# Scores per head as 32x32 products in two attentions, with queries stored as projected and the turned probabilities copied by one engine

## The chip, the core and the metric

The kernel runs on one core of a Trainium2 chip. The engines are TensorE (PE; its weight loads stand in the profile as PEld), VectorE (DVE), ScalarE (ACT), GpSimd (POOL) and SyncE (SP), which issues the transfers. Each engine works through its own list of instructions in order, and semaphores order the engines among each other. The metric is the device time of one execution, in microseconds.

## What is computed

The reference is a small model of six layers, each added to its input, on x of 32 batches x 32 positions x 512. Layers 2 and 4 are the "narrow" attentions: 16 heads of 32 dimensions each, 32 queries against 32 keys in each batch. In layer 4 the keys and values come from a context.

```python
def _L0_attn_ref(x, Wqkv, bqkv, Wo, bo):          # layer 2
    kqv = (x @ Wqkv + bqkv).reshape(b, s, 3, NUM_HEADS, HEAD_SIZE)
    scores = jnp.einsum('bsnh,btnh->bnst', k, q) / math.sqrt(HEAD_SIZE)
    scores = jnp.triu(scores) + -10000.0 * jnp.tril(ones, k=-1)
    attn = jax.nn.softmax(scores, axis=2)
    out = jnp.einsum('bnkq,bknh->bqnh', attn, v)
    return out.reshape(b, s, NUM_HEADS * HEAD_SIZE) @ Wo + bo
def _L1_xattn_ref(q, latent_kv, Wq, Wkv_expand, Wout):   # layer 4
    qp = q @ Wq.T
    k, v = jnp.split(latent_kv @ Wkv_expand.T, 2, axis=-1)
    scores = jnp.einsum('bhqd,bhkd->bhqk', qh, kh) * inv_sqrt_d
    attn = jax.nn.softmax(jnp.where(causal, scores, jnp.finfo(scores.dtype).min), axis=-1)
    out = jnp.einsum('bhqk,bhkd->bhqd', attn, vh)
    return out.transpose(0, 2, 1, 3).reshape(b, sq, H) @ Wout.T
x = x + _L0_attn_ref(_layernorm(x, axis=-1), ...)
x = x + _L1_xattn_ref(_layernorm(x, axis=-1), ctx_512, ...)
```

## The kernel before

The 1024 positions lie in X as 8 tiles of 128 (a tile is 4 batches). The layers follow one another in blocks; every engine reaches the end of a block before the next begins. A narrow attention (names `sa_` for layer 2, `xa_` for layer 4) has two blocks.

**Projections** (`narrow_projections`). The layer norm comes first: DVE works out the statistics of all tiles in a row of tiny steps (L182 to L195), then normalises a tile at a time into HN (L201). PE turns it (L256), ACT copies it to HT (L265), and DVE stores the rounding rest HT_low (L222). In `xa_` PE also makes half a chunk of keys behind each tile (L1223), which needs the context `xa_lat` from memory. Then each of the 4 chunks of 128 query features is made in two halves of 512 columns, 12 products each (L138 to L140), into two PSUM banks in turn; a bank is free again when ACT has copied it out. The weights are cast by ACT (L1269) and their rest is taken by DVE (L1313). The queries go into BIG as one block-diagonal matrix per batch and chunk: POOL clears all of BIG first (L1211, 4 times 128x4096), and ACT copies each half in four pieces of 32 partitions (L1299, L1301), one per head. In `sa_` keys and values follow in the same way.

**Attend** (`narrow_attend`, `softmax_parts`). For each tile t:

- PE: scores (L1387), 16 products of 128x128 stationary, block-diagonal queries with 32 moving key columns.
- DVE: `before_exp` (L1092 to L1101: scale, mask, maximum, subtract); ACT: exp (L1105); DVE: `after_exp` (L1110 to L1114: sum, reciprocal, multiply).
- PE: turn (L1122, 4 products); then the turned probabilities are spread to `probsT`, block-diagonal over the 4 batches: two pieces by ACT (L1142), two by DVE (L1129).
- PE: values (L1398, 16 products of 32 output partitions); ACT copies (L1429), DVE takes the rest (L1443).
- PE: output (12 products, L138 to L140); DVE adds it to X (L1450) and takes the statistics of the next norm (L170).

`steps` writes these out by hand, tile t+2 ahead of tile t, so each engine has one fixed list. In the first attend block of `sa_` POOL also adds the output bias `sa_bo` to X (L1377).

Of the kernel before, what the change touches and what calls it, by code (L numbers as in the profile page):

```python
# [7 lines left out]
ALU = mybir.AluOpType  # L8
# [6 lines left out]
P = 128  # L15
# [61 lines left out]
def build(nc, dram, out):  # L77
    ctx = ExitStack()
    with ctx:
# [970 lines left out]

        def softmax_parts(name, stack, scale, mask, multiply):

# [96 lines left out]
            def values_ready(pe, t):  # L1149
                pe.wait_ge(spread_a, t + 1)  # L1150
                pe.wait_ge(spread_v, t + 1)

# [11 lines left out]
        def narrow_projections(name, use, cross, qd, kT, v):  # L1164

# [3 lines left out]
            with stack:  # L1169
# [16 lines left out]
                wv_high_done, wv_low_done = sem(name + "_wv_high"), sem(name + "_wv_low")  # L1186
                q_clear = sem(name + "_q_clear")
                proj_done = sem(name + "_proj")
# [76 lines left out]
                def _(act):  # L1265
# [20 lines left out]
                    for m in range(CHUNKS):  # L1286
                        for j in range(2):
                            if m >= DC:
                                continue
                            if j == 0:  # L1290
                                act.wait_ge(q_clear, m + 1)
                            n = 2 * m + j
                            act.wait_ge(proj_done, n + 1)
                            for h in range(GH):
                                lo = h * HD
                                dst = qd[lo:lo + HD, m, j * B // 2:(j + 1) * B // 2, h * S:(h + 1) * S]
                                src = PS[lo:lo + HD, PROJ_RING[n % 2], :].rearrange("p (b s) -> p b s", s=S)
                                if cross:
                                    last = act.activation(dst, src, ACT.Copy)  # L1299
                                else:  # L1300
                                    last = act.activation(dst, src, ACT.Identity, bias=bqk[lo:lo + HD, m:m + 1])  # L1301
                            last.then_inc(q_copied, 1)
# [40 lines left out]

        def narrow_attend(name, scale, mask, multiply, cross, qd, kT, v):

            stack = ExitStack()
            HD = D // H
            with stack:
# [4 lines left out]
                wo_low = sb(name + "_wo_low", [P, DC, D], F32R, stack=stack)  # L1353
                bo = None if cross else sb(name + "_bo", [P, D], stack=stack)
                o_in, bo_in = sem(name + "_o_in"), sem(name + "_bo_in")
# [3 lines left out]
                bias_done = sem(name + "_bias")  # L1359
                sm = softmax_parts(name, stack, scale, mask, multiply)  # L1360
                PV_BANK, OUT_BANK = (4, 5), (6, 7)
                block = stack.enter_context(nc.Block())

                @block.sync
                def _(sp):
                    sp.dma_start(wo_raw[:, :, :], dram["wo1x" if cross else "wo0a"]).then_inc(o_in, 16)
                    if not cross:
                        sp.dma_start(bo[:, :], dram["bo0"]).then_inc(bo_in, 16)

                @block.gpsimd  # L1370
                def _(pool):
                    sm["clear"](pool)
                    if not cross:

                        pool.wait_ge(bo_in, 16)
                        for t in range(NT):
                            pool.tensor_tensor(X[:, t, :], X[:, t, :], bo[:, :], ALU.add).then_inc(bias_done, 1)  # L1377

                @block.tensor
                def _(pe):  # L1380
                    def score(t):
                        if t >= 2:
                            pe.wait_ge(sm["comp_done"], t - 1)
                        for b in range(t * BPT, (t + 1) * BPT):
                            for c in range(DC):
                                at = c * P + b % BPT * S
                                last = pe.matmul(PS[:, SCORE_BANK[t % 2], at:at + S], qd[:, c, b, :],  # L1387
                                                 kT[:, c, b * S:(b + 1) * S], start=True, stop=True)
                        last.then_inc(sm["score_done"], 1)
# [24 lines left out]

                    steps((2, score), (0, value), (-1, output), (1, lambda t: sm["turn"](pe, t)))

# [15 lines left out]

                @block.vector
                def _(dve):
# [11 lines left out]
                    def residual(t):  # L1446
# [5 lines left out]
                        if t:  # L1452
                            tile_stats(dve, t - 1, added)

                    steps((1, lambda t: sm["after_exp"](dve, t)), (2, lambda t: sm["before_exp"](dve, t)),
                          (0, low), (-1, residual), (1, lambda t: sm["spread_vector"](dve, t)))
                    tile_stats(dve, NT - 1, added)

        def narrow_attention(name, use, scale, mask, multiply, cross):

            stack = ExitStack()
            with stack:

                qd = BIG[:, :].rearrange("p (c b k) -> p c b k", c=DC, b=B)
                kT = sb(name + "_kT", [P, DC, TOK], stack=stack)
                v = sb(name + "_v", [P, NT, D], stack=stack)
                narrow_projections(name, use, cross, qd, kT, v)
                narrow_attend(name, scale, mask, multiply, cross, qd, kT, v)

# [153 lines left out]
        def wide_attend(kT, v, wo, o_in):  # L1623

            stack = ExitStack()
            with stack:
                sm = softmax_parts("wa", stack, float(1.0 / np.sqrt(np.float32(HD1))), 2, False)
                o_done, o_copied = sem("wa_o_done"), sem("wa_o_copied")
# [399 lines left out]
```

## Time and profile before

| | us |
|---|---|
| median of 3 runs (1454.99 to 1462.31) | 1461.63 |
| the profiled execution | 1460.48 |
| its span, first to last instruction | 1458.7 |
| `sa_` projections | 532.4 to 627.4 |
| `sa_` attend | 627.4 to 720.95 |
| `xa_` projections | 902.3 to 961.7 |
| `xa_` attend | 961.7 to 1052.2 |

PE is busy for 86% of the span, DVE for 67%, ACT for 47%, POOL for 31%; the granted TensorE clock is 0.896 of full speed on average. The two narrow attentions take 338 us of the span. The blocks end one after the other, so time saved inside one of these four blocks moves everything behind it forward.

### The profile page before, as it was taken

How to read it: one execution, taken by the hardware profiler on the slowest of the kernel's cores; microseconds unless marked ns; L12 is line 12 of the kernel's file. 1: busy time of each engine (PE TensorE's matmuls, PEld its weight loads, DVE VectorE, ACT ScalarE, POOL GpSimd, SP SyncE). 2: the span in 40 equal slices, each digit the busy share in tenths (PEclk: the TensorE clock that was granted, in tenths of full speed). 3: DMA queues.
4: the chain of work that ended last, by engine and by line, in shares of the span. 5: the costliest groups of instructions: out<-in, count | busy, mean ns of one | idle time of the engine just before them, and what ended most of it. 6: DMA issues, size and time to landing. Idle time of an engine off the chain costs nothing. (4 is left out here: it accounts for less than half of the span.)

```text
span 1458.7 us, 17164 instructions
## 1 busy us (share of the span) xinstructions
PE 1247.9 (86%) x6258; PEld 938.0 (64%) x6274; DVE 976.6 (67%) x1567; ACT 687.6 (47%) x1198; POOL 451.9 (31%) x348
## 2 busy tenths in 40 slices
PE   5999998799999958999571265899699999899799
PEld 4666654588867846898430143578578887578555
DVE  6777786599974753358669996447676535567566
ACT  3565564688873517122165331632255513555273
POOL 1565555677830030040054762100035520000000
PEclk9999999899999988968886577877889997999899
DMA  4333431324323620010230001000111110046301
GB/s 165 126 119 118 131 103 40 82 70 123 83 71 118 245 94 0 1 37 1 72 137 0 0 1 58 1 30 1 37 47 48 44 31 14 0 173 245 116 1 58
DMA packets 64051, 103.69 MB, mean 71 GB/s; under 512 B 22400, under 2 KB 43232, under 8 KB 58848
## 3 DMA queue, kind: packets, MB, share of 16 engines
q1 hardware_dynamic: 63968, 102.59, 21.3%
q8 instruction: 51, 0.84, 0.2%
q14 instruction: 32, 0.26, 0.1%
HBM read 92.07 MB, written 10.50 MB: 70 GB/s over the span
## 5 line engine op out<-in xcount | busy, mean ns | idle before, releaser
L583 POOL TENSOR_TENSOR roped<-roped,turned 128x512 f32<-128x512 f32 x96 | 125.8, 1326 | 98.5 <-DVE turned L549 98.5
L1795 PE MATMUL PS<-ident,BIG 128*128 128x128 f32 x256 | 39.5, 321 | 72.9 <-DVE BIG L241 71.7
L256 PE MATMUL PS<-ident,HN 128*128 128x128 f32 x192 | 40.3, 355 | 69.8 <-DVE HN L201 49.6
L1795 PEld LDWEIGHTS PS<-ident,BIG 128*128 128x128 f32 x256 | 35.7, 167 | 78.2 <-issue 56.0
L256 PEld LDWEIGHTS PS<-ident,HN 128*128 128x128 f32 x192 | 29.9, 183 | 85.7 <-DVE HN L201 44.2
L549 DVE TENSOR_TENSOR roped<-PS,rope_q_sb 128x512 f32<-128x512 f32 x96 | 65.6, 683 | 16.6 <-ACT turned L489 12.6
L1211 POOL MEMSET BIG<- 128x4096 f32 x8 | 28.4, 3590 | 142.7 <-POOLq L860 110.1
L1873 ACT ACTIVATE f_hq<-PS,negm 128x512 bf16<-128x512 f32 x64 | 40.3, 690 | 67.8 <-PE PS L1795 67.7
L1782 PE MATMUL PS<-f_w,f_xq 128*128 128x512 bf16 x248 | 61.0, 400 | 10.2 <-ACT f_xq L267 9.4
L819 DVE TENSOR_REDUCE nmax<-PS 128x1 f32<-128x257 f32 x128 | 54.4, 425 | 20.9 <-PE PS L719 20.0
L1883 POOL TENSOR_TENSOR BIG<-BIG,f_b 128x2048 f32<-128x2048 f32 x8 | 37.6, 4735 | 99.0 <-DMA f_beta<-in_beta 98.4
L719 PE MATMUL PS<-kT,BIG 128*128 128x257 f32 x256 | 62.7, 389 | 2.5 <-ACT kT L783 2.5
L138 PE MATMUL PS<-wa_HT,wa_wqk 128*128 128x512 f32 x160 | 63.2, 395 | 1.6 <-DVE wa_HT_low L222 1.6
L768 ACT ACTIVATE PS<-PS,nmax 128x257 f32<-128x257 f32 x128 | 57.2, 447 | 12.8 <-DVE nmax L819 12.8
L139 PE MATMUL PS<-wa_HT_low,wa_wqk 128*128 128x512 f32 x160 | 62.8, 393 | 0.0
L140 PE MATMUL PS<-wa_HT,wa_wqk_low 128*128 128x512 f32 x160 | 62.8, 392 | 0.0
L1805 PE MATMUL PS<-f_w,f_hq 128*128 128x512 bf16 x248 | 59.2, 394 | 0.4
L1587 POOL TENSOR_TENSOR BIG<-BIG,wa_turned 128x512 f32<-128x512 f32 x32 | 46.7, 1458 | 39.6 <-DVE wa_turned L1609 39.6
L719 PEld LDWEIGHTS PS<-kT,BIG 128*128 128x128 f32 x256 | 49.3, 194 | 11.1 <-ACT kT L783 2.7
L952 PE MATMUL PS<-wa_out_w,wa_out_part 128*128 128x512 f32 x128 | 51.0, 398 | 5.8 <-DVE wa_out_part_low L989 5.4
L201 DVE TENSOR_SCALAR HN<-X,meanvar,rstd 128x512 f32<-128x512 f32 x48 | 38.0, 801 | 23.7 <-PE PS L256 23.5
L138 PE MATMUL PS<-HT,wq 128*128 128x512 f32 x128 | 52.2, 408 | 1.6 <-DVE HT_low L222 1.6
(279 smaller groups left out, 3746.6 us busy)
## 6 DMA issues: line engine op xcount, KB each, us to landing
raw<-in_ffw SPq DMA_DIRECT2D x16, 1024.0 KB, 4.9
xo_raw<-in_ffw SPq DMA_DIRECT2D x8, 1024.0 KB, 5.7
f_w<-ternary SPq DMA_DIRECT2D x4, 2048.0 KB, 10.6
wa_out_raw<-in_ffw SPq DMA_DIRECT2D x8, 1024.0 KB, 5.6
wa_raw<-in_wqk SPq DMA_DIRECT2D x20, 256.0 KB, 2.6
wq_raw<-in_wq SPq DMA_DIRECT2D x16, 256.0 KB, 2.6
kv<-in_ctx SPq DMA_DIRECT2D x32, 128.0 KB, 2.7
kt<-in_ctx SPq DMA_DIRECT2D x64, 64.0 KB, 2.6
```

What stands on the lines that cost most here:

```text
L138: pe.matmul(psum, w, x, start=(n == 0), stop=False)
L139: pe.matmul(psum, w, x_low, start=False, stop=False)
L140: ins = pe.matmul(psum, w_low, x, start=False, stop=(n == last))
L256: last = pe.transpose(PS[:, banks[t % 2], c * P:(c + 1) * P], HN[:, t % 2, c * P:(c + 1) * P], ident[:, :])
L549: return dve.tensor_tensor(by_batch(dst), by_batch(src), table(k, m), ALU.mult)
L583: added = pool.tensor_tensor(roped[:, h % 2, m, cols], roped[:, h % 2, m, cols], turned[:, m, cols], ALU.add)
L719: pe.matmul(PS[:, g, 0:L], by_batch[:, b, g * P:(g + 1) * P], kT[:, b % 2, 0:L], start=True, stop=True).then_inc(score_done, 1)
L768: act.activation(PS[:, g, 0:L], PS[:, g, 0:L], ACT.Exp, bias=nmax[:, b % 2, g:g + 1], accum_out=rsum[:, b % 2, g:g + 1]).then_inc(exp_done, 1)
L819: dve.tensor_reduce(nmax[:, b % 2, g:g + 1], PS[:, g, 0:L], AX_X, ALU.max, negate=True).then_inc(max_done, 1)
L1782: last = pe.matmul(up_banks(n)[:, f * 512:(f + 1) * 512], xq[:, d, t * P:(t + 1) * P], w1[:, d, at:at + 512], start=(d == 0), stop=(d == D ...
L1795: last = pe.transpose(PS[:, f, c * P:(c + 1) * P], hid[:, t, k * P:(k + 1) * P], ident[:, :])
L1805: last = pe.matmul(PS[:, DOWN_BANKS[t % 2], :], hq[:, t % 2, k, :], w2[:, k, :], start=(k == 0), stop=(k == FC - 1))
```

## The change

- The queries stay in BIG as they are projected, 4 chunks of 128 x 1024 columns. The clearing of BIG by POOL goes, and each half is copied by ACT in one instruction of 128 partitions.
- A score product is now made per head: 32 rows of the array by 32 columns, the four heads of a chunk on the diagonal of the array. A tile takes 64 products of 32x32 stationary with 32 moving columns, where it took 16.
- In the narrow attentions ACT copies all four pieces of the turned probabilities (`shared` is False); the wide attention keeps its two and two.
- In `narrow_attend` the steps are written as value, output, turn, score on PE, copy, spread, exp on ACT, and the cast of `wo` stands ahead of exp(1).
- The output bias is loaded in the projections and added to X there by POOL, after the last tile is normalised.

```diff
-                    pe.wait_ge(spread_v, t - 1)
+                    if shared:
+                        pe.wait_ge(spread_v, t - 1)
...
-                spread(t, (0, 1), lambda o, i: act.activation(o, i, ACT.Copy)).then_inc(spread_a, 1)
+                spread(t, (0, 1) if shared else range(BPT), lambda o, i: act.activation(o, i, ACT.Copy)
+                       ).then_inc(spread_a, 1)
...
-            for n in range(-2, NT + 1):
+            for n in range(-3, NT + 1):
...
-                @block.gpsimd
-                def _(pool):
-                    for c in range(DC):
-                        pool.memset(qd[:, c].rearrange("p b k -> p (b k)"), 0.0).then_inc(q_clear, 1)
+                        sp.dma_start(bo[:, :], dram["bo0"]).then_inc(bo_in, 16)
+
+                if not cross:
+                    @block.gpsimd
+                    def _(pool):
+                        pool.wait_ge(bo_in, 16)
+                        for t in range(NT):
+                            pool.wait_ge(ln_norm, use * NT + NT)
+                            pool.tensor_tensor(X[:, t, :], X[:, t, :], bo[:, :], ALU.add).then_inc(bias_done, 1)
...
-                            for h in range(GH):
-                                lo = h * HD
-                                dst = qd[lo:lo + HD, m, j * B // 2:(j + 1) * B // 2, h * S:(h + 1) * S]
-                                src = PS[lo:lo + HD, PROJ_RING[n % 2], :].rearrange("p (b s) -> p b s", s=S)
+                            dst, src = q[:, m, j * HALF:(j + 1) * HALF], PS[:, PROJ_RING[n % 2], :]
...
-                                last = pe.matmul(PS[:, SCORE_BANK[t % 2], at:at + S], qd[:, c, b, :],
-                                                 kT[:, c, b * S:(b + 1) * S], start=True, stop=True)
+                                for h in range(GH):
+                                    rows = slice(h * HD, (h + 1) * HD)
+                                    last = pe.matmul(PS[h * S:(h + 1) * S, SCORE_BANK[t % 2], at:at + S],
+                                                     q[rows, c, b * S:(b + 1) * S], kT[rows, c, b * S:(b + 1) * S],
+                                                     start=True, stop=True)
...
-                    steps((2, score), (0, value), (-1, output), (1, lambda t: sm["turn"](pe, t)))
+                    steps((0, value), (-1, output), (1, lambda t: sm["turn"](pe, t)), (3, score))
...
-                        if t == 0:
-                            act.wait_ge(o_in, 16)
-                            act.activation(wo[:, :, :], wo_raw[:, :, :], ACT.Copy).then_inc(wo_high_done, 1)
...
-                    steps((2, lambda t: sm["exp"](act, t)), (0, copy), (1, lambda t: sm["spread_scalar"](act, t)))
+                    steps((0, copy), (1, lambda t: sm["spread_scalar"](act, t)), (2, exp))
...
-                          (0, low), (-1, residual), (1, lambda t: sm["spread_vector"](dve, t)))
+                          (0, low), (-1, residual))
```

On PE the order of the steps is the same as before. At the start of `sa_` attend, before (BIG holds the queries, `sa_kT` the keys, `sa_comp` the probabilities):

```order
L1387 MATMUL PS<-sa_kT,BIG 128x32 x32
L1122 MATMUL PS<-ident,sa_comp 128x128 x4
L1387 MATMUL PS<-sa_kT,BIG 128x32 x16
L1398 MATMUL PS<-sa_probsT,sa_v 32x128 x16
L1122 MATMUL PS<-ident,sa_comp 128x128 x4
L1387 MATMUL PS<-sa_kT,BIG 128x32 x16
```

And now, at the same place on PE:

```order
L1381 MATMUL PS<-sa_kT,BIG 32x32 x128
L1123 MATMUL PS<-ident,sa_comp 128x128 x4
L1381 MATMUL PS<-sa_kT,BIG 32x32 x64
L1393 MATMUL PS<-sa_probsT,sa_v 32x128 x16
L1123 MATMUL PS<-ident,sa_comp 128x128 x4
L1381 MATMUL PS<-sa_kT,BIG 32x32 x64
```

Only the count and the shape of the score products have changed there. On ACT, in the same block, before:

```order
L1105 ACTIVATE sa_comp<-sa_comp 128x512 x2
L1142 ACTIVATE sa_probsT<-PS 32x16x32 x2
L1105 ACTIVATE sa_comp<-sa_comp 128x512
L1425 ACTIVATE sa_wo<-sa_wo_raw 128x2048
L1429 ACTIVATE sa_aT<-PS 128x512
L1142 ACTIVATE sa_probsT<-PS 32x16x32 x2
```

And now on ACT:

```order
L1105 ACTIVATE sa_comp<-sa_comp 128x512
L1143 ACTIVATE sa_probsT<-PS 32x16x32 x4
L1426 ACTIVATE sa_wo<-sa_wo_raw 128x2048
L1105 ACTIVATE sa_comp<-sa_comp 128x512
L1421 ACTIVATE sa_aT<-PS 128x512
L1143 ACTIVATE sa_probsT<-PS 32x16x32 x4
```

The spread has four pieces, the exp of the tile after next comes behind the spread, and the cast of `sa_wo` comes ahead of the first value product. On POOL, from the end of layer 1 into `sa_`, as a difference:

```order
-L1211 MEMSET BIG 128x4096 x4
-L1169 UNCONDITIONAL_BRANCH
-L1370 UNCONDITIONAL_BRANCH
+L1213 UNCONDITIONAL_BRANCH
+L1218 TENSOR_TENSOR X<-X,sa_bo 128x512 x8
+L1172 UNCONDITIONAL_BRANCH
+L1367 UNCONDITIONAL_BRANCH
```

The four memsets of BIG leave the start of the projections, and the eight bias additions come into them.

## Rows read from the trace of the kernel before

**Rows 1.** Stretches from:to (us): length, busy us of each engine, granted clock.

```profile
627.40:720.95 93.55, 83.83 (x640) 74.86 (x640) 65.71 (x97) 21.95 (x34) 15.67 (x10) 0.76 0.04 15
...
627.40:659.30 31.90, 31.54 (x200) 30.57 (x200) 20.78 (x28) 7.80 (x10) 15.67 (x10) 0.52 0.12 42
```

**Rows 2.** Timeline, start of sa_: start us, us, engine, line, operation, count, idle before.

```profile
532.43 14.19 POOL L1211 MEMSET BIG<- 128x4096 f32 x4 [110.12 <-POOLq L860]
...
533.15 2.82 DVE L184 TENSOR_SCALAR veps<-meanvar 128x8 f32<-128x8 f32 x1
...
539.68 7.67 DVE L201 TENSOR_SCALAR HN<-X,meanvar,rstd 128x512 f32<-128x512 f32 x3
547.27 0.68 DVE L222 TENSOR_TENSOR sa_HT_low<-PS,sa_HT 128x512 fp32r<-128x512 f32 x1
```

**Rows 3.** Timeline of DVE, start of the wide attention (its block starts at 1052.2).

```profile
1052.95 0.17 DVE L184 TENSOR_SCALAR veps<-meanvar 128x8 f32<-128x8 f32 x1
...
1054.82 1.00 DVE L201 TENSOR_SCALAR HN<-X,meanvar,rstd 128x512 f32<-128x512 f32 x2
...
1057.20 0.69 DVE L222 TENSOR_TENSOR wa_HT_low<-PS,wa_HT 128x512 fp32r<-128x512 f32 x1
```

**Rows 4.** Transfers (KB each, us from issue to landing), and first PE work needing them.

```profile
sa_wqkv<-in_wqkv SPq DMA_DIRECT2D x1, 3072.0 KB, 10.1
...
553.75 0.77 PE L138 MATMUL PS<-sa_HT,sa_w 128*128 128x512 f32 x1 [0.50 <-ACT sa_w L1269]
...
xa_lat<-in_lat SPq DMA_DIRECT2D x1, 512.0 KB, 4.4
...
914.07 1.92 PE L1223 MATMUL PS<-xa_lat,xa_wkv 128*128 128x512 f32 x2
```

**Rows 5.** Timeline, query and key products of sa_: PE, ACT and DVE.

```profile
560.77 0.50 PE L138 MATMUL PS<-sa_HT,sa_w 128*128 128x512 f32 x1 [1.57 <-DVE sa_HT_low L222]
...
567.27 5.54 ACT L1301 ACTIVATE BIG<-PS,sa_bqk 32x512 f32<-32x512 f32 x8
...
582.64 0.47 PE L138 MATMUL PS<-sa_HT,sa_w 128*128 128x512 f32 x1 [0.49 <-ACT BIG L1301]
...
601.99 0.75 DVE L1328 TENSOR_SCALAR sa_kT<-PS,sa_bqk 128x512 f32<-128x512 f32 x1 [1.97 <-PE PS L140]
```

**Rows 6.** Timeline of PE in the attend blocks (x32: two records per fp32 product).

```profile
640.74 6.88 PE L1387 MATMUL PS<-sa_kT,BIG 128*128 128x32 f32 x32
647.54 1.94 PE L1398 MATMUL PS<-sa_probsT,sa_v 128*32 128x128 f32 x32
...
664.32 3.66 PE L1387 MATMUL PS<-sa_kT,BIG 128*128 128x32 f32 x32
667.91 1.08 PE L1398 MATMUL PS<-sa_probsT,sa_v 128*32 128x128 f32 x32
671.77 0.60 PE L1122 MATMUL PS<-ident,sa_comp 128*128 128x128 f32 x4
672.21 3.66 PE L1387 MATMUL PS<-sa_kT,BIG 128*128 128x32 f32 x32
...
712.01 1.08 PE L1398 MATMUL PS<-sa_probsT,sa_v 128*32 128x128 f32 x32 [2.42 <-issue]
...
981.60 1.94 PE L1398 MATMUL PS<-xa_probsT,xa_v 128*32 128x128 f32 x32
...
1043.29 1.08 PE L1398 MATMUL PS<-xa_probsT,xa_v 128*32 128x128 f32 x32 [2.42 <-issue]
```

**Rows 7.** One line's records: ns min/median/max, first and last start, forms.

```profile
L1398 PE MATMUL PS<-sa_probsT,sa_v x256: 269/297/423, 647.5 to 712.8; 128*32 128x128 f32 x128
```

**Rows 8.** Timeline, softmax of the first xa_ tile on DVE; ACT's spread, two pieces.

```profile
967.30 0.69 DVE L1092 SCALAR_TENSOR_TENSOR xa_comp<-PS,masks 128x512 f32<-128x512 f32 x1 [5.88 <-PE PS L1387]
...
971.15 0.69 DVE L1114 TENSOR_TENSOR xa_comp<-xa_comp,xa_inv 128x512 f32<-128x512 f32 x1
...
691.89 1.19 ACT L1142 ACTIVATE sa_probsT<-PS 32x512 f32<-32x512 f32 x2 [1.21 <-PE PS L1122]
```

More of the change, by code:

```diff
@@ L1049, in build, with softmax_parts @@
         SCORE_BANK, TURN_BANK = (0, 1), (2, 3)
-        def softmax_parts(name, stack, scale, mask, multiply):
+        def softmax_parts(name, stack, scale, mask, multiply, shared):
             comp = sb(name + "_comp", [P, 3, G * P], stack=stack)
@@ L1150, in values_ready @@
                 pe.wait_ge(spread_a, t + 1)
-                pe.wait_ge(spread_v, t + 1)
+                if shared:
+                    pe.wait_ge(spread_v, t + 1)
             return dict(clear=clear, begin=begin, before_exp=before_exp, exp=exp, after_exp=after_exp, turn=turn,
@@ L1162, in steps, with narrow_projections @@
                         part(n + ahead)
-        def narrow_projections(name, use, cross, qd, kT, v):
+        def narrow_projections(name, use, cross, q, kT, v, bo, bias_done):
             stack = ExitStack()
@@ L1186, in narrow_projections @@
                 wv_high_done, wv_low_done = sem(name + "_wv_high"), sem(name + "_wv_low")
-                q_clear = sem(name + "_q_clear")
+                bo_in = sem(name + "_bo_in")
                 proj_done = sem(name + "_proj")
@@ L1289, in _ @@
                                 continue
-                            if j == 0:
-                                act.wait_ge(q_clear, m + 1)
                             n = 2 * m + j
                             act.wait_ge(proj_done, n + 1)
-                            for h in range(GH):
-                                lo = h * HD
-                                dst = qd[lo:lo + HD, m, j * B // 2:(j + 1) * B // 2, h * S:(h + 1) * S]
-                                src = PS[lo:lo + HD, PROJ_RING[n % 2], :].rearrange("p (b s) -> p b s", s=S)
[L1298 to L1302, printed above, removed]
+                            dst, src = q[:, m, j * HALF:(j + 1) * HALF], PS[:, PROJ_RING[n % 2], :]
+                            if cross:
+                                act.activation(dst, src, ACT.Copy).then_inc(q_copied, 1)
+                            else:
+                                act.activation(dst, src, ACT.Identity, bias=bqk[:, m:m + 1]).then_inc(q_copied, 1)
                         if m + 2 < CHUNKS:
@@ L1342, in _, with narrow_attend @@
                                               ).then_inc(v_copied, 1)
-        def narrow_attend(name, scale, mask, multiply, cross, qd, kT, v):
+        def narrow_attend(name, scale, mask, multiply, cross, q, kT, v, bias_done):
             stack = ExitStack()
@@ L1353, in narrow_attend @@
                 wo_low = sb(name + "_wo_low", [P, DC, D], F32R, stack=stack)
-                bo = None if cross else sb(name + "_bo", [P, D], stack=stack)
-                o_in, bo_in = sem(name + "_o_in"), sem(name + "_bo_in")
+                o_in = sem(name + "_o_in")
                 wo_high_done, wo_low_done = sem(name + "_wo_high"), sem(name + "_wo_low")
@@ L1358, in narrow_attend @@
                 out_done, added = sem(name + "_out"), sem(name + "_added")
-                bias_done = sem(name + "_bias")
-                sm = softmax_parts(name, stack, scale, mask, multiply)
+                sm = softmax_parts(name, stack, scale, mask, multiply, False)
                 PV_BANK, OUT_BANK = (4, 5), (6, 7)
@@ L1366, in _ @@
                     sp.dma_start(wo_raw[:, :, :], dram["wo1x" if cross else "wo0a"]).then_inc(o_in, 16)
-                    if not cross:
-                        sp.dma_start(bo[:, :], dram["bo0"]).then_inc(bo_in, 16)
                 @block.gpsimd
@@ L1372, in _ @@
                     sm["clear"](pool)
[L1373 to L1377, printed above, removed]
                 @block.tensor
@@ L1429, in copy, with exp @@
                         act.activation(aT[:, t % 2, :, :], contexts(t), ACT.Copy).then_inc(a_copied, 1)
-                    steps((2, lambda t: sm["exp"](act, t)), (0, copy), (1, lambda t: sm["spread_scalar"](act, t)))
+                    def exp(t):
+                        if t == 1:
+                            act.wait_ge(o_in, 16)
+                            act.activation(wo[:, :, :], wo_raw[:, :, :], ACT.Copy).then_inc(wo_high_done, 1)
+                        sm["exp"](act, t)
+                    steps((0, copy), (1, lambda t: sm["spread_scalar"](act, t)), (2, exp))
                 @block.vector
@@ L1462, in narrow_attention @@
             with stack:
-                qd = BIG[:, :].rearrange("p (c b k) -> p c b k", c=DC, b=B)
+                q = BIG[:, 0:DC * TOK].rearrange("p (c n) -> p c n", c=DC)
+                bo = None if cross else sb(name + "_bo", [P, D], stack=stack)
+                bias_done = sem(name + "_bias")
                 kT = sb(name + "_kT", [P, DC, TOK], stack=stack)
                 v = sb(name + "_v", [P, NT, D], stack=stack)
-                narrow_projections(name, use, cross, qd, kT, v)
-                narrow_attend(name, scale, mask, multiply, cross, qd, kT, v)
+                narrow_projections(name, use, cross, q, kT, v, bo, bias_done)
+                narrow_attend(name, scale, mask, multiply, cross, q, kT, v, bias_done)
         qT = BIG[:, :].rearrange("p (g b k) -> p g b k", g=G, b=B)
@@ L1626, in wide_attend @@
             with stack:
-                sm = softmax_parts("wa", stack, float(1.0 / np.sqrt(np.float32(HD1))), 2, False)
+                sm = softmax_parts("wa", stack, float(1.0 / np.sqrt(np.float32(HD1))), 2, False, True)
                 o_done, o_copied = sem("wa_o_done"), sem("wa_o_copied")
```

## The prediction

> **What bounds the kernel now.** I read the stretches by stage first, then the timeline inside each stage. In the attend block PE is busy for 83.83 of 93.55 us, at a mean granted clock of 0.76; in its first 31.90 us the clock is 0.52, that is 1.2 GHz nearly throughout, although PE is busy for 31.54 of them [rows 1]. All that PE does there until its last microsecond is scores, turns and values. One score step takes 6.88 us at the low clock and 3.66 at 2.4 GHz [rows 6]. So attend is bound by PE, and scores are its largest step.
>
> The start of each projections block is bound by something else. POOL clears BIG for 14.19 us. Beside it, DVE's tiny step L184 takes 2.82 us, and three normalisations take 7.67 us; the first HT_low starts at 547.27, 14.9 us after the block [rows 2]. In the wide attention, with nothing on POOL, the same steps take 0.17 us and 1.00 us for two, and the same HT_low comes at 1057.20, 5.0 us after its block starts at 1052.2 [rows 3]. I read this as DVE being held by the memset, since lines, shapes and operands are the same. The `xa_` block has the same four memsets and the same long steps.
>
> **The change part by part.** The sum is made against the profiled execution, 1460.5 us, which is 1.1 us below the median of the three runs.
>
> *1. The memsets go, layer norm of `sa_`.* By DVE alone the norm comes 14.9 - 5.0 = 9.9 us sooner. What is late next is the weight transfer: `sa_wqkv`, issued at the block's start (532.4), lands 10.1 us later, at 542.5; the cast on ACT and the rest on DVE follow, 0.6 and 0.7 us, so the first product can start at about 543.9 where it started at 553.75 [rows 4]. The bias `sa_bo` (256 KB beside 3072) now shares that queue, a twelfth of 10.1 us at most, 0.8; I take half of it. Gain 9.8 - 0.4 = 9.4 us.
>
> *2. The same in `xa_`.* Here the keys need `xa_lat`, landing 4.4 us after its issue, so at about 907 in a block that starts at 902.3; the first key product ran at 914.07 [rows 4]. That is 7.0 us at least. DVE alone would give 9.9. The transfer is late only for the first tile, while two more normalisations were held before, so I take a little more than its bound, 7.7.
>
> *3. Query copies.* ACT's four pieces per half cost 5.54 us for eight [rows 5], 2.77 a half, and with the weight cast (0.63 per two halves) ACT is slower than PE's 2.72 us a half, which is what one key copy and DVE's wait for the next half make, 0.75 + 1.97. PE needed 582.64 - 560.77 = 21.87 us for seven halves, where 7 x 2.72 = 19.04 [rows 5]. One copy of 128x512 costs about what one piece did (0.69), so PE sets the pace: gain 2.8 us. In `xa_` only 4 chunks exist and its pieces carry no bias; between nothing and half of 2.8, I take 0.5.
>
> *4. The bias moved.* Eight POOL additions run after the last normalisation, so beside products, when DVE only splits weights a chunk ahead. Cover: 5.4 us of products per chunk; nobody waits for POOL before the first residual. Cost 0; if a split ran twice as long, still under that cover.
>
> *5. A score step.* It has 64 fp32 products, so 128 records of load and product, where 32 took 3.58 us to the next step. The nearest row is the value step, whose stationary also has 32 columns: 32 records in 1.08 us at 2.4 GHz, 1.94 at 1.2 [rows 6]. Taking off the last record's own 0.27 and 0.42 us, the shortest and the longest of that line [rows 7], a record comes each 0.81/31 = 26 ns or 1.52/31 = 49 ns. By that a score step costs 128 x 26 = 3.3 us or 128 x 49 = 6.3 us. The value step streams 128 columns, a score record 32: if streaming paces the values, scores can go at up to a quarter, but the issue of the pairs need not. At full clock I take 3.3 us. At the low clock I take 38 ns, halfway between the two spacings, 4.8 us, keeping 3.3 and 6.3 as ends.
>
> The Trainium skill ("TensorEngine Tiling (Array Packing)", Instruction Overhead) says each matmul has about 60 cycles of overhead, so that one with a single moving column lasts as long as one with 60, and warns against taking the tiling factor from a dimension that is already small. It speaks against this change, which makes four times as many products of 32 columns. By it a step would cost 128 x 25 ns, an estimate of 3.2 us at 2.4 GHz: the same sum as by the row, and the row's 26 ns does not contradict it.
>
> *6. Start of attend, to the first value.* Before: 647.54 - 627.4 = 20.1 us [rows 1, 6]. After, PE has three scores and a turn in front of it, 3 x 4.8 + 0.9 = 15.3 us (a turn takes 672.21 - 671.77 = 0.44 us at full clock); the other path is one score, the softmax (967.30 to 971.84, 4.6 us, 5.3 with the second mask step of `sa_`), a turn, and ACT's four pieces, twice 1.19 [rows 8]: 4.8 + 5.3 + 1.2 + 2.4 = 13.7 plus semaphores. So 15.3, gain 4.8 in `sa_`, 4.6 in `xa_`. The ends 3.3 and 6.3 give 12.5 and 19.8 us.
>
> *7. From first value to last.* Before: 712.01 - 647.54 = 64.5 us and 1043.29 - 981.60 = 61.7, seven periods [rows 6]. At full clock a period is 672.21 - 664.32 = 7.9 us, all PE. Seven are 55.2, so 9.3 and 6.5 us come from low-clock stretches and waits. After, PE needs 7.9 - 3.6 + 3.3 = 7.6 in the five periods that hold a score. The last two hold none; there PE waits for ACT's spread: turn, 2.4 us of pieces, value and output, 7.0. Sum 52.0. A period wholly at the low clock was score 6.9, value 1.9, output 5.4 (twice the 2.72 of 12 products) and turn 0.9, 15.1 (excess 7.2), and is 13.0 after (excess 5.4), so I scale the excess by 5.4/7.2 to 7.0 and 4.9 us. Result 59.0 and 56.9: gains 5.5 and 4.8 us.
>
> DVE loses 1.40 us of copies per tile and needs some 6.7 us a period, ACT 3.6; both hide behind PE. In its list the exp of t+2 stands behind the spread of t+1, so a late turn delays it; DVE asks for that exp a period later, hence 0.
>
> Sum: 9.4 + 7.7 + 2.8 + 0.5 + 4.8 + 4.6 + 5.5 + 4.8 = 40.1 us. 1460.5 - 40.1 = **1420 us**.
>
> **The rivals.**
>
> *A. The diagonal tiles run side by side.* Load and product of 32 columns would then cost a quarter of the value's spacing times two, 13 ns (27 at the low clock): scores 1.7 and 3.4 us. Start of attend 12.6 and 11.9; periods are bound by ACT's spread at 7.0, 49 us, with the excess halved, 4.8 and 3.4. Gains 7.5 + 8.0 + 10.7 + 9.3 = 35.5 in place of 19.7: 1405 us. For: neighbouring records use different rows and columns. Against: the value's four column tiles already differ and still come 26 ns apart. The Trainium skill ("TensorE: Matmul & The Clock Gate", Packing small matmuls) has tiles of different rows and columns overlap with about 4 ns between starts; no row here has different rows.
>
> *B. A pair costs twice the value's spacing*, since loads and products in separate rows do not overlap: 52 ns at either clock, 6.7 us. Start of attend 3 x 6.7 + 0.9 = 21.0, five periods 11.0, two 7.0, and 0.55 of the excess: 74.1 and 72.6. Loss 0.9 + 1.1 + 9.6 + 10.9 = 22.5, against 20.4 from parts 1 to 3: 1463 us. Against: load and product together take 26 ns in the values. Halfway, 38 ns at either clock, gives about 1433.
>
> *C. Slower: the clock stays low in the loop.* Less of the array works in a score step, and the granted clock stayed at 0.52 while PE ran only scores, turns and values [rows 1]. If all periods run at 1.2 GHz, five cost 13.0 and two 10.9, 86.8 us: loss 22.3 + 25.1, less 9.4 and 20.4: 1478 us. It decides from a mean period of about 11.1 us, three quarters of it at the low clock. Against: the output's 12 products of 512 columns, behind which scores ran at 3.66 us again [rows 6], are unchanged and take a larger share of a period.
>
> *D. The long DVE steps have another cause than the memset.* Parts 1 and 2 vanish: 1437 us. Against: [rows 3].
>
> **How the numbers follow.** My case 0.62, A 0.14, B and the halfway price 0.11, C 0.06, D 0.07. My case alone spans 1411 to 1433 (scores at 3.3 or 6.3 us at the low clock). Down to A's upper side and up to D's time, 1402 to 1438, about 2 in 10 are left out: B, C and the outer half of A and D. This kernel's measurement can tell about 0.5% from no change, so faster is below 1454.3, slower above 1468.9. Faster: my case, A, D and half of B, 0.88; same, the rest of B, 0.06; slower, C, 0.06.
>
> **What would show it.** In the changed profile L184 should take 0.17 us in all blocks and the first `sa_` product start 11 to 12 us after its block; PE's gaps behind query copies should be gone; the score group should have 128 records in 3.3 us at 2.4 GHz and start to first value should be near 15 us; the period near 7.6 us with a clock near 0.85. A long L184, a score group over 5 us at full clock, or a clock near 0.5 behind the first outputs would each prove a step wrong.

## The result, and the profile after

The changed kernel takes 1398.46 us (median of 4 runs, 1397.12 to 1400.11), the one before 1458.31 (4 runs beside it, 1453.66 to 1462.31): a ratio of 0.9591, 95% interval 0.9554 to 0.9629. The forecast was 1420 us, 1402 to 1438. The direction was right, and the time lies 3.5 us below the range.

By stages of the two profiled executions (spans 1458.7 and 1398.2 us; each stage runs from the first transfer that SP issues for it to the first of the next):

| stage | before | after | gain | forecast |
|---|---|---|---|---|
| `sa_` projections | 95.00 | 83.35 | 11.65 | 12.2 |
| `sa_` attend | 93.53 | 70.56 | 22.97 | 10.3 |
| layer between | 181.40 | 179.42 | 2.0 | 0 |
| `xa_` projections | 59.35 | 50.40 | 8.95 | 8.2 |
| `xa_` attend | 90.52 | 73.87 | 16.65 | 9.4 |
| all the rest | 938.9 | 940.6 | -1.7 | 0 |

So the projections went by the forecast, and the two attend blocks gave twice theirs. First the projections: DVE, POOL and PE at the start of `sa_` after the change, to be held against [rows 2, 4] (start us, us, engine, line, operation, count, idle before).

```profile
535.06 0.17 DVE L184 TENSOR_SCALAR veps<-meanvar 128x8 f32<-128x8 f32 x1
...
536.93 1.00 DVE L201 TENSOR_SCALAR HN<-X,meanvar,rstd 128x512 f32<-128x512 f32 x2
...
539.31 0.69 DVE L222 TENSOR_TENSOR sa_HT_low<-PS,sa_HT 128x512 fp32r<-128x512 f32 x1
...
545.95 0.77 PE L138 MATMUL PS<-sa_HT,sa_w 128*128 128x512 f32 x1 [1.06 <-ACT sa_w L1276]
...
548.11 9.98 POOL L1218 TENSOR_TENSOR X<-X,sa_bo 128x512 f32<-128x512 f32 x8 [123.89 <-DVE HN L201]
...
872.82 2.08 PE L1230 MATMUL PS<-xa_lat,xa_wkv 128*128 128x512 f32 x2 [1.21 <-DMA xa_lat<-in_lat]
```

L184 is back at 0.17 us, the first HT_low comes 5.0 us after its block starts at 534.34, and the first product 11.6 us after it, where it was 21.3. What is late now is the weights' cast, and in `xa_` (block at 867.67) the transfer, as forecast; there the first key product comes 6.6 us sooner than before. The bias on POOL has no one waiting.

Now PE in the attend block, against [rows 6].

```profile
617.75 1.92 PE L1381 MATMUL PS<-sa_kT,BIG 32*32 32x32 f32 x203 [1.05 <-PEq L1172]
624.32 0.96 PE L1381 MATMUL PS<-sa_kT,BIG 32*32 32x32 f32 x53 [4.66 <-issue]
...
628.98 1.94 PE L1393 MATMUL PS<-sa_probsT,sa_v 128*32 128x128 f32 x32
...
634.10 1.93 PE L1381 MATMUL PS<-sa_kT,BIG 32*32 32x32 f32 x128
...
648.45 0.60 PE L1123 MATMUL PS<-ident,sa_comp 128*128 128x128 f32 x4
648.98 1.29 PE L1381 MATMUL PS<-sa_kT,BIG 32*32 32x32 f32 x128
651.52 1.08 PE L1393 MATMUL PS<-sa_probsT,sa_v 128*32 128x128 f32 x32 [1.26 <-ACT sa_probsT L1143]
652.54 0.50 PE L138 MATMUL PS<-sa_wo,sa_aT 128*128 128x512 f32 x1
...
658.47 1.08 PE L1393 MATMUL PS<-sa_probsT,sa_v 128*32 128x128 f32 x32 [1.26 <-ACT sa_probsT L1143]
...
679.31 1.08 PE L1393 MATMUL PS<-sa_probsT,sa_v 128*32 128x128 f32 x32 [2.47 <-ACT sa_probsT L1143]
```

A score step of 128 records takes 1.29 us at 2.4 GHz and 1.93 at 1.2, where 3.66 and 6.88 stood in [rows 6]. A record is one weight load with its product, and an fp32 product makes two. Taking off the last record's own 0.19 and 0.26 us, a record comes each 8.6 or 13 ns. The first value comes 11.3 us after the block starts. The period is 6.95 us (651.52 to 658.47; the last five of the seven in `sa_` take this), and PE now waits 1.26 us in it for ACT's four-piece spread, about 2.5 us in the last two. Stretches of the same execution, against [rows 1] (from:to, length, busy us of PE, PEld, DVE, ACT and POOL, granted clock, DMA share, GB/s). The first is `sa_` from its start to its first value, the others are first to last value, in `sa_` and in `xa_`.

```profile
617.70:629.00 11.30, 5.98 (x391) 5.31 (x391) 7.15 (x11) 4.42 (x7) 3.54 (x2) 0.73 0.29 96
629.00:679.30 50.30, 36.63 (x968) 29.48 (x964) 40.42 (x64) 26.68 (x43) 0.00 (x0) 0.93 0.01 3
...
928.80:981.60 52.80, 39.92 (x968) 31.91 (x968) 36.38 (x58) 26.83 (x43) 0.00 (x0) 0.86 0.01 3
```

PE is busy for 36.6 of 50.3 us, where it was busy for 57.0 of 64.5 before: it no longer bounds the loop.

### The profile page after: what moved, and what is told of

It is laid out like the page before. It is cut to its first block and busy times, and to the rows that moved or that the text cites. A ratio compares the mean times of both kernels' runs of the same rounds, so it can differ in the third digit from the quotient of the medians.

```text
span 1398.2 us, 20160 instructions
## 1 busy us (share of the span) xinstructions
PE 1182.4 (85%) x7810; PEld 871.5 (62%) x7810; DVE 931.3 (67%) x1535; ACT 675.8 (48%) x1182; POOL 421.4 (30%) x340
## 5 line engine op out<-in xcount | busy, mean ns | idle before, releaser
L549 DVE TENSOR_TENSOR roped<-PS,rope_q_sb 128x512 f32<-128x512 f32 x96 | 65.6, 684 | 16.6 <-ACT turned L489 12.6
L819 DVE TENSOR_REDUCE nmax<-PS 128x1 f32<-128x257 f32 x128 | 54.4, 425 | 20.1 <-PE PS L719 19.1
L768 ACT ACTIVATE PS<-PS,nmax 128x257 f32<-128x257 f32 x128 | 57.1, 446 | 12.6 <-DVE nmax L819 12.5
L1782 PEld LDWEIGHTS PS<-f_w,f_xq 128*128 128x128 bf16 x256 | 26.3, 104 | 40.5 <-ACT f_xq L267 9.3
L421 PE MATMUL PS<-roped,wr 128*64 128x512 f32 x192 | 47.3, 630 | 4.2 <-POOL roped L583 4.2
## 6 DMA issues: line engine op xcount, KB each, us to landing
f_w<-ternary SPq DMA_DIRECT2D x4, 2048.0 KB, 10.3
```

The lines of the kernel that those rows point to most:

```text
L549: return dve.tensor_tensor(by_batch(dst), by_batch(src), table(k, m), ALU.mult)
L768: act.activation(PS[:, g, 0:L], PS[:, g, 0:L], ACT.Exp, bias=nmax[:, b % 2, g:g + 1], accum_out=rsum[:, b % 2, g:g + 1]).then_inc(exp_done, 1)
L819: dve.tensor_reduce(nmax[:, b % 2, g:g + 1], PS[:, g, 0:L], AX_X, ALU.max, negate=True).then_inc(max_done, 1)
L1782: last = pe.matmul(up_banks(n)[:, f * 512:(f + 1) * 512], xq[:, d, t * P:(t + 1) * P], w1[:, d, at:at + 512], start=(d == 0), stop=(d == D ...
```

## The experiments

Each kernel is the changed one (or, once, the one before) with one edit, given here in short. All times are medians, and ratios are to the kernel before on the same chip. Within one profile an attend block of the same code differs: 70.6, 72.9 and 75.2 us for `sa_` and 73.9, 69.5 and 73.3 for `xa_` in three kernels that share its code, by how many periods ran at 1.2 GHz; so blocks are compared only by more than that.

**Is it the memset that holds DVE?**

```diff
+    for k in (1, 2, 3):
+        pool.memset(BIG[:, k * DC * TOK:(k + 1) * DC * TOK], 0.0)
```

> The kernel after, with three POOL memsets of 128x4096 put back at the head of each projections block, into columns of BIG that nothing uses; score, spread and order stay new. The memset holds DVE (theory): four of them took 14.19 us, so three take 10.6; L184 grows from 0.17 back to about 2.8 us, the first sa_ product comes 18 to 19 us after its block where it came 11.6, the first xa_ product about 5 us later too, and the time is 1398 + 6.5 + 5 = about 1410 us, with both attend blocks unchanged (70.6 and 73.9). Rival (the long DVE steps came from the strided query tile or another part of the change): L184 stays 0.17 us, first product at 11.6, 1398 us.

Measured: 1411.93 us, ratio 0.9675 (0.9644 to 0.9706). The projections take 90.52 and 56.33 us, 7.2 and 5.9 more than after. POOL and DVE at the start of `sa_`:

```profile
533.09 10.46 POOL L1215 MEMSET BIG<- 128x4096 f32 x3 [110.18 <-POOLq L860]
...
533.80 2.82 DVE L184 TENSOR_SCALAR veps<-meanvar 128x8 f32<-128x8 f32 x1
...
537.34 0.17 DVE L191 TENSOR_TENSOR rt<-rt,veps 128x8 f32<-128x8 f32 x1
537.54 2.56 DVE L193 TENSOR_SCALAR rt<-rt 128x8 f32<-128x8 f32 x1
...
540.34 3.94 DVE L201 TENSOR_SCALAR HN<-X,meanvar,rstd 128x512 f32<-128x512 f32 x2
```

A memset is 10.46 / 3 = 3.49 us, so the three end at 536.6, 540.1 and 543.6. L184 ends at 536.6, L193 at 540.1, and the first of the L201 pair fits 543.6 (the second takes 0.5): each held step is a TENSOR_SCALAR and ends when a memset ends, while the TENSOR_TENSOR between them takes 0.17. The theory holds and rival D of the prediction is out. The Trainium skill ("SBUF — State Buffer", SBUF: two separate sides) describes such a lock between DVE, in its two-port modes, and GpSimd, held for a whole instruction; these rows agree, though none of them shows which mode a DVE step ran in.

**What makes a record cheap?** The same 64 products in another order: head by head, so that neighbours use the same 32x32 tile of the array, or with two such tiles in turn.

```diff
-    for b in tile: for c: for h in range(GH): product(b, c, h)
+    for h in range(GH): for b in tile: for c: product(b, c, h)                        # heads_outside
+    for pair in ((0, 1), (2, 3)): for b in tile: for c: for h in pair: product(b, c, h)  # two_tiles
```

> The kernel after, with the same 64 products of a score step issued head by head, so that neighbouring records fall on the same 32x32 tile and not on four different ones. Overlap of different tiles is what makes a record cheap (theory): records then come no closer than their 32 streamed columns, 13 ns, and up to the 26 ns of the value step; a score group takes 1.7 to 3.3 us at 2.4 GHz where it took 1.29; 1.26 us of that hides in PE's wait for the spread, so the time is 1400 to 1412 us. Rival (records are short by their 32 columns alone, whichever tile they use): 1.29 us again, 1398 us.

Measured: 1436.98 us, ratio 0.9841 (0.9804 to 0.9879), well above what either side expected. PE's scores:

```profile
620.55 11.12 PE L1381 MATMUL PS<-sa_kT,BIG 32*32 32x32 f32 x256 [1.05 <-PEq L1172]
...
632.64 6.47 PE L1381 MATMUL PS<-sa_kT,BIG 32*32 32x32 f32 x128
...
655.07 3.93 PE L1381 MATMUL PS<-sa_kT,BIG 32*32 32x32 f32 x128
```

On one tile a record takes (3.93 - 0.19) / 127 = 29 ns at 2.4 GHz and 49 at 1.2. Before this run I had expected at most 26.

> The kernel after, with the same 64 products of a score step ordered so that neighbouring records alternate between two diagonal tiles (first heads 0 and 1, then 2 and 3) and not among four. Four tiles in turn give 8.6 ns a record at 2.4 GHz and 13 at 1.2; one tile at a time gave 29 and 50. Theory (a record costs its tile's own time divided by the tiles in turn): 15 ns and 25 ns, a score group 2.0 us and 3.3 us; 0.7 us a period hides in PE's wait for the spread, three scores at the start cost 1.4 us each more: 1400 to 1406 us. Rival (any change of tile is enough): 8.6 ns, 1.29 us, 1398 us. Second rival (two tiles do not overlap any better than one): 3.9 us, about 1437 us.

Measured: 1401.99 us, ratio 0.9616 (0.9588 to 0.9645), which the intervals don't part from the kernel after.

```profile
633.30 3.44 PE L1382 MATMUL PS<-sa_kT,BIG 32*32 32x32 f32 x128
...
642.69 2.12 PE L1382 MATMUL PS<-sa_kT,BIG 32*32 32x32 f32 x128
645.24 1.08 PE L1394 MATMUL PS<-sa_probsT,sa_v 128*32 128x128 f32 x32 [0.43 <-ACT sa_probsT L1143]
```

That is 15 ns and 25 ns, as expected, and the longer score comes out of PE's wait for ACT, 0.43 where it was 1.26. One, two and four tiles in turn give 29, 15 and 8.6 ns, or 49, 25 and 13 at 1.2 GHz: the price of a record is that of its tile, shared among the tiles in turn (29 / 4 would be 7.3, so four share it not quite evenly). That is rival A's mechanism. Diagonal tiles differ in their rows and in their columns at once; which of the two counts, no run here tells.

**What do the spread and the order of steps give?** Four kernels: the changed one with both as before (`old_spread_order`), with either (`old_order`, `old_spread`), and the kernel before with both new (`only_spread_order`). Either way of writing PE's steps gives PE the same list, so what the order changes is ACT's list.

```diff
-    PE:   steps((0, value), (-1, output), (1, turn), (3, score))
+    PE:   steps((2, score), (0, value), (-1, output), (1, turn))               # old order
-    ACT:  steps((0, copy), (1, spread_scalar), (2, exp))
+    ACT:  steps((2, exp), (0, copy), (1, spread_scalar))                       # old order
-    ACT spreads four pieces
+    ACT spreads two, DVE two: steps(..., (0, low), (-1, residual), (1, spread_vector))   # old spread
```

> The kernel after, with the old division of the spread (two pieces on ACT, two on DVE) and the old order of steps on PE, ACT and DVE; scores, copies and memsets as after. Theory (the cheap score gives most, and then DVE sets the period): PE needs 5.5 us a period, DVE its 6.7 and 1.4 of copies, so the period is 7.5 to 8.1 us in place of 6.95, start to first value about 12 us, attend 5 to 9 us longer each, 1408 to 1416 us. Rival 1 (spread and order gave nothing): 1398 us. Rival 2 (spread and order gave most of the loop's gain): attend blocks near 85 us, 1425 to 1430 us.

Measured: 1421.36 us, ratio 0.9737 (0.9709 to 0.9765); attend blocks 86.86 and 79.76 us. That lies between my theory, at most 1416 us, and rival 2, at least 1425. DVE shows why (one period, of which 1.32 and 0.26 us are idle), and PE's values wait for it:

```profile
647.18 0.69 DVE L1438 TENSOR_TENSOR sa_aT_low<-PS,sa_aT 128x512 fp32r<-128x512 f32 x1 [1.32 <-ACT sa_aT L1424]
...
648.85 1.40 DVE L1130 COPY sa_probsT<-PS 32x512 f32<-32x512 f32 x2
...
654.19 0.69 DVE L1101 TENSOR_TENSOR sa_comp<-sa_comp,sa_max 128x512 f32<-128x512 f32 x1
656.20 0.69 DVE L1438 TENSOR_TENSOR sa_aT_low<-PS,sa_aT 128x512 fp32r<-128x512 f32 x1 [1.32 <-ACT sa_aT L1424]
...
630.15 1.94 PE L1393 MATMUL PS<-sa_probsT,sa_v 128*32 128x128 f32 x32 [0.93 <-ACT sa_probsT L1143]
...
659.62 1.08 PE L1393 MATMUL PS<-sa_probsT,sa_v 128*32 128x128 f32 x32 [3.56 <-DVE sa_probsT L1130]
...
695.88 1.08 PE L1393 MATMUL PS<-sa_probsT,sa_v 128*32 128x128 f32 x32 [2.42 <-issue]
```

The period is 9.0 to 9.3 us in `sa_`, and mostly 8.5 in `xa_`. In ACT's old list the copy of the context stands behind the exp of two tiles on, which waits for L1101; DVE's next step waits for that copy. It is a loop through two engines. And it was there before the change, which I had not looked for; DVE and ACT of the kernel before:

```profile
663.28 0.69 DVE L1443 TENSOR_TENSOR sa_aT_low<-PS,sa_aT 128x512 fp32r<-128x512 f32 x1 [1.32 <-ACT sa_aT L1429]
...
672.20 0.69 DVE L1443 TENSOR_TENSOR sa_aT_low<-PS,sa_aT 128x512 fp32r<-128x512 f32 x1 [1.32 <-ACT sa_aT L1429]
...
680.17 0.63 ACT L1105 ACTIVATE sa_comp<-sa_comp 128x512 f32<-128x512 f32 x1 [6.58 <-DVE sa_comp L1101]
680.83 0.60 ACT L1429 ACTIVATE sa_aT<-PS 128x512 fp32r<-128x512 f32 x1
...
681.46 0.69 DVE L1443 TENSOR_TENSOR sa_aT_low<-PS,sa_aT 128x512 fp32r<-128x512 f32 x1 [1.32 <-ACT sa_aT L1429]
```

There too it turned in 8.9 and 9.3 us in these lines, longer than PE's 7.9; the value steps of `sa_` in [rows 6] are 9.2 us apart on average, (712.01 - 647.54) / 7. So the cheap score with the old spread and order gains only ahead of the loop: its first value comes 12.2 and 11.2 us after the start of the two blocks, 20.1 and 19.9 before, but from first value to last it takes 65.7 (630.15 to 695.88) and 59.6 us, where the kernel before took 64.5 and 61.7.

> The kernel before, with only the new spread (four pieces on ACT) and the new order of steps; 128x128 score products, memsets and four-piece query copies as before. Theory (the cheap score gives most): PE still needs 7.9 us a period at 2.4 GHz, so both attend blocks stay within 4 us of 93.5 and 90.5, and the time is 1450 to 1460 us. Rival (spread and order free the loop by themselves): periods near 7.0, attend blocks 8 us or more shorter each, under 1445 us.

Measured: 1452.24 us (10 runs, 1442.38 to 1457.59), ratio 0.9946 (0.9920 to 0.9971). By the median the theory holds: with PE's period still 7.9 us at full clock, the new spread and order are worth 0.5%. The one profile, of the fastest of the ten executions (1442.38), has attend blocks of 85.31 and 86.69 us, 8.2 and 3.8 less than before, and so more than the theory allows in `sa_`; how the gain divides in the others is not shown.

> The kernel after, with the old order of steps on PE, ACT and DVE, and the new spread (four pieces on ACT) kept. Together with the old spread the old order cost 23 us. Theory (a loop between DVE and ACT: in ACT's old list the copy of the context stands behind the exp of two tiles on, which waits for nearly all of DVE's work, and DVE's next step waits for that copy, 1.3 us idle a period): DVE's period is its 6.3 us of work, 1.3 of waiting for the copy and 0.3 of semaphores, about 7.9 in place of 6.95, so some 6 us a block and 1408 to 1412 us. Rival 1 (the order is all of it): 1420 us. Rival 2 (the order does nothing, the pieces on DVE do all): 1398 us.

Measured: 1404.60 us, ratio 0.9619 (0.9590 to 0.9648). DVE waits its 1.32 us for the copy again and turns in 7.58 us in most of `sa_`; in `xa_` it falls from 7.5 to 6.95, the period of the kernel after:

```profile
650.31 0.69 DVE L1438 TENSOR_TENSOR sa_aT_low<-PS,sa_aT 128x512 fp32r<-128x512 f32 x1 [1.32 <-ACT sa_aT L1424]
...
657.89 0.69 DVE L1438 TENSOR_TENSOR sa_aT_low<-PS,sa_aT 128x512 fp32r<-128x512 f32 x1 [1.32 <-ACT sa_aT L1424]
```

> The kernel after, with the old division of the spread (two pieces on ACT, two on DVE at the end of its list) and the new order kept. Theory (DVE, busy 6.3 us a period, gets 1.4 us more, and a value step then waits for the end of DVE's list): period 7.9 us in place of 6.95, some 6 us a block, 1408 to 1412 us. Rival 1 (the division is all of it): 1420 us. Rival 2 (the new order hides the copies on DVE): 1398 us, or less, since ACT's spread is half as long and PE's 1.26 us of waiting for it goes.

Measured: 1408.96 us (1405.12 to 1413.13), ratio 0.9659 (0.9621 to 0.9698). The value steps of `sa_` are 7.9 to 8.5 us apart and wait for DVE's copies; most of those of `xa_` are 7.1 apart.

```profile
653.89 1.08 PE L1393 MATMUL PS<-sa_probsT,sa_v 128*32 128x128 f32 x32 [2.32 <-DVE sa_probsT L1130]
```

So when the other is new, the order is worth some 6 us by the medians and 4 by the ratios, which their intervals don't part from nothing, and the spread some 10; together they are worth 21 to 23. The three parts support one another: as shares of before, projections aside (some 20.6 us of the 60), the scores alone give 38 - 21 = 17 us, spread and order alone 8, all three 39. Two bounds ran side by side, PE's 7.9 us, more at the low clock, and the 9.3 us of DVE's and ACT's loop: cheap scores alone leave the second, the new spread and order alone leave the first.

**Do more records still cost nothing?** Each score product issued twice.

```diff
-    for b in range(t * BPT, (t + 1) * BPT):
+    for b in [*range(t * BPT, (t + 1) * BPT)] * 2:
```

> The kernel after, with each score product issued twice in a row of rows (256 records a tile, same output). Theory on the loop: a score of 2.5 us at 2.4 GHz fits in PE's 1.26 us of waiting for the spread, so periods stay within 0.2 us of 6.95; the first two scores, at 1.2 GHz, cost about 2 us each. Theory on the stop of 4.5 us after 203 records (PE runs out of fetched instructions): it comes after the same number of records, now inside the first score, so that the first softmax and the first value come 4 to 6 us later: 1406 to 1412 us. Rival (the stop belongs to the second score, a buffer or another engine): it stays behind the first 256 records, the first value comes 1 to 2.5 us later, 1400 to 1404 us.

Measured: 1446.84 us, ratio 0.9909 (0.9875 to 0.9942); attend blocks 97.80 and 93.58. Every expectation was far too low. PE at the start of the `sa_` attend block and in its loop:

```profile
618.95 1.89 PE L1381 MATMUL PS<-sa_kT,BIG 32*32 32x32 f32 x203 [1.05 <-PEq L1172]
625.44 1.93 PE L1381 MATMUL PS<-sa_kT,BIG 32*32 32x32 f32 x128 [4.59 <-issue]
628.89 1.93 PE L1381 MATMUL PS<-sa_kT,BIG 32*32 32x32 f32 x128 [1.53 <-issue]
632.35 0.96 PE L1381 MATMUL PS<-sa_kT,BIG 32*32 32x32 f32 x53 [1.53 <-issue]
...
664.52 1.82 PE L1381 MATMUL PS<-sa_kT,BIG 32*32 32x32 f32 x192
668.90 1.08 PE L1381 MATMUL PS<-sa_kT,BIG 32*32 32x32 f32 x64 [2.56 <-issue]
```

And an instruction queue in the DMA view of 616 to 690 us (queue, packets, MB, share of 16 engines):

```profile
q8 instruction: 17, 0.28, 1.6%
```

After the same 203 records PE stops for 4.59 us, now inside the first score, as the fetch theory says. Then it stops after each 128 products, which with their loads are 256 instructions, 3.45 us apart; and the instruction queue moves 0.28 / 17 MB, some 16 KB, a packet. The kernel after moves 11 packets there between 617 and 690 us, and 8 tiles of 352 PE instructions are 11 times 256. The Trainium skill ("Advanced Engine Details and Errata", ISA Cache) gives 16 KB, or 256 instructions, as one line of an instruction cache; these rows agree. With two tiles in turn PE uses its 203 records in 3.1 us where it took 1.9, stops for only 3.82 us, and goes on 6.95 us after its first product, here 6.49: when the next instructions come hardly depends on how fast PE used the last. What I had missed is that the stops go on in the loop: 608 instructions a tile at the 3.45 us that 256 take come to 8.2 us, more than the 6.95 us period (the five periods with a score measured 9.8 and 9.7 us on average, some of them at the low clock). The kernel after has 352 a tile, 4.7 us by the same pace, and stops only at the start of the block.

**The query copies.** Cut into four pieces of 32 partitions again.

```diff
-    act.activation(q[:, m, half], PS[:, bank], ACT.Identity, bias=bqk[:, m:m + 1])
+    for h in range(GH): act.activation(q[rows(h), m, half], PS[rows(h), bank], ACT.Identity, bias=bqk[rows(h), m:m + 1])
```

> The kernel after, with the query copies cut into four pieces of 32 partitions as before the change, same layout otherwise. Theory (ACT then sets the pace of the query products in sa_, and little in xa_): sa_ projections 2 to 3 us longer, xa_ 0 to 1, 1400 to 1402 us. Rival (PE's pace is set by the low clock and the copies never mattered): 1398 us.

Measured: 1405.54 us (6 runs, 1399.35 to 1408.96), ratio 0.9636 (0.9607 to 0.9665). The profile has 85.36 and 50.69 us of projections, 2.0 and 0.3 more than after, and PE's waits for the pieces are back:

```profile
562.21 0.47 PE L138 MATMUL PS<-sa_HT,sa_w 128*128 128x512 f32 x1 [0.51 <-ACT BIG L1306]
568.45 0.47 PE L138 MATMUL PS<-sa_HT,sa_w 128*128 128x512 f32 x1 [0.50 <-ACT BIG L1306]
```

The eight kernels with one-piece copies and no memset, the kernel after among them, have 82.2 to 83.8 and 48.5 to 50.4 us of projections, so the theory holds for `sa_`, and the 0.3 us of `xa_` is less than these differ among themselves. Why the median is 7 us up and not 2.3 stays open: in the profiled execution `sa_` attend, whose code is untouched, had more low-clock periods (75.20 us for 70.56), but one profile doesn't show that it is so in all.

**A better order.** The loop's bound after is the chain value, output, turn, spread. With the output behind turn and score, the spread is hidden.

```diff
-    PE:   steps((0, value), (-1, output), (1, turn), (3, score))
+    PE:   steps((0, value), (1, turn), (3, score), (-1, output))
-    DVE:  (0, low), (-1, residual)
+    DVE:  (0, low), (-2, residual)
```

> The kernel after, with PE's list as value, turn, score, output (the output stood behind the value), and the residual one tile later; nothing else. Theory (the loop is bound by value, output, turn and ACT's spread in a chain, 1.26 us of it idle on PE): output and score, 4 us, now run while ACT spreads, so that wait goes; DVE's 6.3 us and its 0.7 us wait for the exp bound the period, 6.3 to 6.9 us; 1 to 4 us less a block, one step more at its end: 1390 to 1398 us. Rival 1 (DVE and its wait for the exp already bind at 6.95): 1398 to 1400 us. Rival 2 (with longer lists the clock falls, or the residual's delay lengthens the tail by more than the loop gives): 1400 to 1406 us.

Measured: 1384.90 us (5 runs, 1381.00 to 1386.16), ratio 0.9481 (0.9455 to 0.9508), about 1% faster than the kernel after; attend blocks 66.04 and 63.88 us. PE runs without a wait, a period of 5.80 us:

```profile
654.57 1.08 PE L1393 MATMUL PS<-sa_probsT,sa_v 128*32 128x128 f32 x32
655.58 0.66 PE L1123 MATMUL PS<-ident,sa_comp 128*128 128x128 f32 x4
656.17 1.29 PE L1381 MATMUL PS<-sa_kT,BIG 32*32 32x32 f32 x128
657.39 0.50 PE L138 MATMUL PS<-sa_wo,sa_aT 128*128 128x512 f32 x1
...
660.37 1.08 PE L1393 MATMUL PS<-sa_probsT,sa_v 128*32 128x128 f32 x32
```

It gained more than the theory's 1390 to 1398. I had DVE as the next bound at 6.3 us. Its list does turn in 6.2 to 6.5 us, but PE runs ahead of it for three periods and waits for it only in the last two, 0.34 and 1.75 us. The two low-clock periods at the head of `sa_` gained nothing: 7.66 and 9.50 us, where the kernel after has 7.67 and 7.93.

## Why the prediction was off

The sum was 40.1 us, and the spans differ by 60.5. Of the 20.4 between, 19.9 lie in the attend blocks.

1. and 2. **Memsets.** Right, cause and size: in `sa_` the first product comes 9.7 us sooner for 9.4, and the `xa_` projections are 8.95 us shorter for 8.2 with the copies. The first `xa_` key product came 6.6 us sooner, a little less than the 7.0 that I gave as the least.
3. **Query copies.** Right in `sa_`: 2.0 us by their own experiment, for 2.8. The 0.3 us of `xa_`, for 0.5, is less than kernels with the same copies differ.
4. **Bias.** Right: 0, nobody waits for it.
5. **The score step: this failed.** I took the value step's spacing [rows 6, 7], 26 ns, as the nearest row, since its stationary also has 32 columns. Measured, 8.6 ns: 1.29 us for 3.3, and 1.93 at the low clock for 4.8. The spacing that I used is close to what one tile used again and again costs (29 and 49 ns), so the number was sound for the wrong case. Rival A had the mechanism, and 1.7 and 3.4 us; it stood at 0.14, since I read the value's four column tiles as proof that differing tiles don't help. A value record streams 128 columns and uses all rows, so it could not speak for records whose rows differ. By the Trainium skill ("TensorEngine Tiling (Array Packing)", Instruction Overhead) a matmul costs some 60 cycles; the 8.6 ns of a record are about 21 cycles at 2.4 GHz, so the trace is against that rule for tiles in turn, while the 29 ns of one tile are near it.
6. **Start to first value.** Followed from step 5: 11.3 and 10.8 us, for 15.3 by my price and 12.6 and 11.9 by A's. Part of it went to PE's stop of 4.66 us after 203 records, which no row of before had shown; since the softmax ran beside it, it held the turn by 0.9 us (norm done at 624.33, turn at 625.22).
7. **First value to last.** 50.3 and 52.8 us for 59.0 and 56.9. The two ACT-bound periods were right in kind and size (7.0 forecast, 6.95 measured), and with the cheap score all seven wait for ACT's spread, five of them in `sa_` at 6.95. But my account of the loop before was wrong: I called its period 7.9 us, all PE, took that seven times, and laid the remaining 9.3 us to the low clock and waits. The last two of the seven hold no score before either, and PE waits 3.78 and 2.42 us in them; and DVE and ACT already ran a loop of 8.9 to 9.4 us in `sa_`, beside PE's. That the new order and spread break it was in none of my terms, and is worth 21 to 23 us once the scores are cheap. My figure for after was built up afresh and had them in it without saying so; with the measured price of a score, a forecast that had kept the old spread and order would have been that much too fast.

With a price near mine the sum would have been too fast: `heads_outside`, with scores of 3.93 and 6.47 us for my 3.3 and 4.8, needs 1437 us, near the 1433 that I gave for the upper end of the low-clock price. Halfway between the low-clock ends was too low for that case. The chances that I left outside the range add up to 0.28, more than the 2 in 10 that I named.

Rival B and rival C fell with the score's price: the granted clock rose to 0.93 and 0.86 from first value to last, from the 0.80 and 0.82 that these stretches had before, though PE is less busy. The 2.0 us in the untouched layer lie inside what this stage shows among all these kernels, 177.5 to 181.6 us.

## What to carry to other kernels

When products use 32x32 tiles, issue them so that neighbours fall on different diagonal tiles; the price of a record is then shared, and a row that repeats one tile, or that streams more columns over all rows, is no guide to it. Before you call an engine the bound, lay the starts of one step per period side by side on every engine: a loop through two in-order lists can turn slower than the busiest engine, and then a cheaper step shows its worth only together with a new order. Count instructions too: many small products can outrun their fetch.

## What the hardware showed beside this

Four diagonal tiles in turn take a load and a product each 8.6 ns at 2.4 GHz, two tiles 15, one 29. Instructions arrived in packets of some 16 KB, and where PE used 256 of its own faster than in 3.45 us it stopped with nothing else to wait for that the profile shows; the first stop of a block, 4.0 to 5.3 us with four tiles in turn, fell beside the 1 MB transfer of the output weights, and whether that transfer lengthens it was not tried. A POOL memset held DVE's TENSOR_SCALAR steps for most of its 3.5 us, even one of 8 columns.
